# A new order of the four engine loops in a fused attention and feed-forward kernel

## What was changed

All four engines get a new loop. The functions are cut finer (one bank, one half, one gelu at a time) and their calls are put in another order. On TensorE the first half of the output projection goes ahead of the next query projections, the second key projection goes from ahead of the scores to behind them, the mask goes ahead of the previous feed-forward's last product, and the two value projections stand apart. On ScalarE one of the two value copies moves between the gelus, the load of the table for the exponential moves to behind the first copy of the transposed output, and the last key copies stand directly together. The feed-forward's small products and its output get banks of their own (the gates stay in a bank of the scores, the other half of W1's product moves out of it), and each wait names only what last used the bank. The products of W1 with the layernorm's bias are made once for all layers in the prologue; W1 of layers 1 to 5 is loaded early into the frames of v for this, and these are cleared after it. Of the four loops only the new lines are shown, in the order of GpSimd, ScalarE, TensorE and VectorE; the old ones stand in the kernel above.

```diff
-GATE_BANK, A_BANK, CEN_BANK, Y2_BANK = 4, 5, 6, 7
-BC_COL, VAR_COL, Y2_COL, BIAS_COL = 128, 0, 128, 256
+GATE_BANK, A_BANK, Y2_BANK, Y_BANK, CEN_BANK, SPREAD_BANK, NORM_BANK = 4, 7, 7, 6, 6, 6, 5
+CEN_COL, BC_COL, Y_COL, Y2_COL = 0, 128, 256, 384
+VAR_COL, BIAS_BANK, BIAS_COL = BC_COL, 7, 0
...
+        w1_early = [w1[0][:, :]] + [vf[:, :, :, :].rearrange("p a w n -> p (a w n)")[:, 2 * DI * j:2 * DI * j + 2 * DI] for j in range(LAYERS - 1)]
...
-            sp.wait_ge(cleared, 1)
+            for L in range(1, LAYERS):
+                sp.dma_start(w1_early[L], w1_d[L * P:L * P + P, :]).then_inc(in_w1_early, 16)
+            sp.wait_ge(frames_cleared, 1)
...
+            pool.wait_ge(f_bsum, 1)
+            pool.memset(vf[:, :, :, :], 0.0).then_inc(frames_cleared, 1)
+            def weights(g):
+                if live(g + 1) and g == FIRST_TILE[TILES[g + 1][0]] and TILES[g][0] + 1 < LAYERS:
+                    tables(TILES[g][0] + 1)
+                if g - 1 in SPLIT_STEP:
+                    weights_low(*SPLIT_STEP[g - 1])
+            for g in range(-1, G + 1):
+                if live(g + 1):
+                    add_halves(g + 1, 0, 0)
+                    add_halves(g + 1, 0, 1)
+                if live(g - 1):
+                    ffn_inv_deviation(g - 1)
+                    ffn_diagonal(g - 1)
+                if live(g + 1):
+                    fold_squares(g + 1)
+                    add_halves(g + 1, 1, 0)
+                    add_halves(g + 1, 1, 1)
+                    unit(g + 1, 0)
+                    unit(g + 1, 1)
+                weights(g)
...
+            for g in range(-3, G):
+                if live(g + 2):
                     square(g + 2, 3)
+                    evac_v(g + 2, 0)
+                if live(g + 1):
                     probabilities(g + 1)
+                if live(g):
                     load_table(ACT.Gelu, g)
+                if live(g + 1):
                     evac_p(g + 1, 0)
+                if live(g):
+                    ffn_gelu(g, 0)
+                if live(g + 2):
+                    evac_v(g + 2, 1)
+                if live(g):
+                    ffn_gelu(g, 1)
+                    ffn_gelu(g, 2)
+                weights(g)
+                if live(g + 1):
                     evac_p(g + 1, 1)
+                if live(g + 2):
+                    carry_k(g + 2)
+                if live(g + 1):
+                    evac_o(g + 1, 0)
+                if live(g):
+                    load_table(ACT.Exp, g)
+                if live(g + 3):
+                    square(g + 3, 0)
+                if live(g + 1):
+                    evac_o(g + 1, 1)
+                if live(g + 3):
+                    square(g + 3, 1)
+                if live(g + 2):
+                    evac_q(g + 2, 0)
+                    evac_q(g + 2, 1)
+                if live(g + 3):
+                    square(g + 3, 2)
+                if live(g + 2):
+                    evac_k(g + 2, 0, 0)
+                    evac_k(g + 2, 0, 1)
+                    evac_k(g + 2, 1, 0)
+                    evac_k(g + 2, 1, 1)
+                if live(g + 1):
+                    ffn_square(g + 1)
+                    ffn_scale(g + 1)
...
+            pe.wait_ge(in_w1_early, 16 * (LAYERS - 1))
+            pe.wait_ge(in_w1[0], 16)
+            pe.wait_ge(in_prm, 16)
+            pe.wait_ge(v_copied, GROUPS)
+            for L in range(LAYERS):
+                for h in range(2):
+                    for k in range(3):
+                        i, c0 = BIAS_COL + 6 * L + 3 * h + k, DI * h + P * k
+                        mm = pe.matmul(ps[0:KT[k], BIAS_BANK, i:i + 1], w1_early[L][:, c0:c0 + KT[k]], prm[:, L, L_B:L_B + 1], start=True, stop=True)
+            mm.then_inc(f_bsum, 1)
...
+            def project(g, c):
+                pe.wait_ge(xs_low, g + 1)
+                pe.wait_ge(w_low, PARTS * TILES[g][0] + 1 + c // 2)
+                if c == 0:
+                    if g >= 2:
+                        pe.wait_ge(o_normed, 2 * g - 3)
+                    elif g >= 1:
+                        pe.wait_ge(rotated, 4 * g - 1)
+                elif c == 1:
+                    if g >= 2:
+                        pe.wait_ge(o_normed, 2 * g - 2)
+                    elif g >= 1:
+                        pe.wait_ge(rotated, 4 * g)
+                elif c == 2:
+                    pe.wait_ge(rotated, 4 * g + 1)
+                elif c == 3:
+                    pe.wait_ge(rotated, 4 * g + 2)
+                elif c == 4:
+                    if g >= 1:
+                        pe.wait_ge(k_evac, 4 * g - 2)
+                elif c == 5:
+                    if g >= 1:
+                        pe.wait_ge(k_evac, 4 * g)
                 cols = slice(c * 512, c * 512 + 512)
                 for i, (x, w) in enumerate(((0, wlo), (1, whi), (0, whi))):
                     mm = pe.matmul(ps[:, (QK_BANK + V_BANK)[c], :], xs[:, g % 2, x, :], w[TILES[g][0] % 2][:, cols], start=(i == 0), stop=(i == 2))
+                mm.then_inc(qk_projected if c < 4 else v_projected, 1)
...
+            def ffn_gates(g, b):
                 L = TILES[g][0]
                 pe.wait_ge(f_xn, g + 1)
+                if L:
+                    pe.wait_ge(in_w1[L % 2], 16 * (L // 2) + 16)
+                if b == 0:
+                    if g >= 1:
+                        pe.wait_ge(f_x, 2 * g)
+                elif b == 1:
+                    if g + 1 < G:
+                        pe.wait_ge(shifted, g + 2)
+                    elif g >= 1:
+                        pe.wait_ge(f_gelu, 3 * g)
+                    else:
+                        pe.wait_ge(shifted, g + 1)
+                first, bank, done = ((0, A_BANK, f_a), (DI, GATE_BANK, f_gate))[b]
+                for k in range(3):
+                    mm = pe.matmul(ps[0:KT[k], bank, k * P:k * P + P], w1[L % 2][:, first + P * k:first + P * k + KT[k]], fxn[:, :], start=True, stop=True)
+                mm.then_inc(done, 1)
...
+            for g in range(-3, G):
+                if live(g + 1):
+                    transpose_q(g + 1, 0)
+                    transpose_q(g + 1, 1)
+                if live(g + 2):
+                    project(g + 2, 2)
+                if live(g + 1):
                     transpose_k(g + 1, 0)
                     transpose_k(g + 1, 1)
+                if live(g):
+                    project_o(g, 1)
+                if live(g + 1):
+                    scores(g + 1, 0)
+                if live(g):
                     ffn_centre(g)
+                if live(g + 1):
+                    scores(g + 1, 1)
+                if live(g):
                     ffn_variance(g)
+                if live(g + 2):
+                    project(g + 2, 3)
+                    project(g + 2, 4)
+                if live(g):
                     ffn_spread(g)
+                if live(g + 2):
+                    project(g + 2, 5)
+                if live(g + 1):
+                    transpose_p(g + 1, 0)
+                if live(g):
+                    ffn_gates(g, 1)
+                    ffn_gates(g, 0)
+                if live(g + 1):
+                    values(g + 1, 0)
+                    transpose_p(g + 1, 1)
+                if live(g + 2):
+                    mask_scores(g + 2)
+                if live(g):
+                    ffn_out(g)
+                if live(g + 1):
+                    transpose_o(g + 1, 0)
+                    values(g + 1, 1)
+                    project_o(g + 1, 0)
+                if live(g + 3):
+                    project(g + 3, 0)
+                if live(g + 1):
+                    transpose_o(g + 1, 1)
+                if live(g + 3):
+                    project(g + 3, 1)
...
             for g in range(-2, G + 1):
+                if live(g):
+                    row_sums(g)
                     inv_sums(g)
+                if live(g + 1):
+                    square_sums(g + 1)
+                if live(g - 1):
+                    ffn_gated(g - 1, 0)
+                if live(g + 1):
+                    guard_sums(g + 1)
+                if live(g - 1):
+                    ffn_gated(g - 1, 1)
+                if live(g + 1):
+                    inv_norms(g + 1, 0)
+                if live(g - 1):
+                    ffn_gated(g - 1, 2)
+                if live(g):
                     output(g, 0)
+                if live(g + 1):
+                    inv_norms(g + 1, 1)
+                    inv_norms(g + 1, 2)
+                    inv_norms(g + 1, 3)
+                if live(g - 1):
+                    ffn_add_x(g - 1)
+                if live(g + 1):
+                    inv_norms(g + 1, 4)
+                    inv_norms(g + 1, 5)
+                if live(g + 2):
                     round_x(g + 2)
+                if live(g + 1):
+                    inv_norms(g + 1, 6)
+                    inv_norms(g + 1, 7)
+                if live(g + 2):
                     rest_of_x(g + 2)
+                if live(g):
```

(175 more changed lines are left out.)

274 lines of the change are left out of this document (56 added, 218 removed).

## The computation

```python
# x: (1, 2048, 128) float32
h = layernorm(x) * (1 + ca) + sa
x = x + ga * quaternion_memory(h)        # the prologue of the kernel
h = layernorm(x) * (1 + cb) + sb
# then six layers on h, DIM 128, 16 heads of 64, windows of 32 tokens:
for i in range(6):
    # attention on shift_tokens(h)
    q, k, v = split(shift_tokens(h) @ Wqkv[i])
    q, k = l2norm(q) * qs[i], l2norm(k) * ksc[i]
    q, k = rotary(q), rotary(k)                       # xPos scales, cos and sin
    out = local_attention(q, k, v)                    # own and previous window, softmax
    h = out @ Wo[i] + h
    # feed-forward on shift_tokens(h)
    xn = layernorm(shift_tokens(h)) * g[i] + bln[i]
    a, gate = split(xn @ W1[i] + b1[i])               # 341 each
    h = (a * gelu(gate)) @ W2[i] + b2[i] + h
x = x + gb * h
```

## The kernel as it stood

| | |
|---|---|
| time, median of 3 runs | 521.66 us (521.58 to 521.85) |
| time of the profiled execution | 520.66 us |
| span of its slowest core | 518.4 us (cores: 513.0 to 518.5 us) |
| TensorE matmul busy | 405.6 us, 78% |
| VectorE busy | 370.7 us, 72% |
| ScalarE busy | 321.0 us, 62% |
| GpSimd busy | 319.7 us, 62% |
| chain that ended last, by engine | PE 54%, DVE 17%, ACT 14%, issue 9%, DMA 2% |

### Profiler output for the unedited kernel

One profiled execution on the slowest core, in us unless ns is written; L12 is line 12 of the kernel. 1 busy time (PEld: TensorE's weight loads), 2 busy tenths in 40 slices (PEclk: granted clock), 3 DMA queues, 4 the chain that ended last, 5 costly groups with the idle time before them and its releaser, 6 DMA issues.

```text
span 518.4 us, 12160 instructions; the slowest of 8 cores (513.0 to 518.5 us)
## 1 busy us (share of the span) xinstructions
PE 405.6 (78%) x4595; PEld 338.2 (65%) x4595; DVE 370.7 (72%) x828; ACT 321.0 (62%) x592; POOL 319.7 (62%) x227
## 2 busy tenths in 40 slices
PE   2637126479888899898899898897988988988785
PEld 2425014358677688687778776786877877777674
DVE  4589953685886876967868868768779678678442
ACT  2540013366785796786886867966967857768541
POOL 4075302557775767787677967777767976576300
PEclk9887655698999999999999999999999999999985
DMA  7910005514335233553254553336431641341300
GB/s 171 276 66 1 0 0 169 157 52 113 108 98 117 85 87 83 175 136 100 85 123 121 163 128 101 105 82 195 133 83 60 163 109 43 83 118 47 82 2 16
DMA packets 24057, 52.29 MB, mean 101 GB/s; under 512 B 2720, under 2 KB 6816, under 8 KB 24000
## 3 DMA queue, kind: packets, MB, share of 16 engines
q1 hardware_dynamic: 24000, 51.51, 36.6%
HBM read 40.69 MB, written 10.81 MB: 99 GB/s over the span
## 4 chain that ended last, share of the span: by engine, by line
PE 54%; DVE 17%; ACT 14%; issue 9%; DMA 2%; POOL 1%; SPq 1%; DVEq 0%; ACTq 0%; POOLq 0%
PE ps L658 17%; PE ps L685 11%; PE ps L720 7%; PE ps L757 7%; ACT L506 4%; ACT pr L510 3%; PE ps L741 2%; PE ps L808 2%; ACT vs L487 2%; DMA tr<-in_x 2%; PE ps L710 2%; DVE fg L1129 2%; PE ps L776 1%; DVE rn L880 1%; ACT fg L537 1%
## 5 line engine op out<-in xcount | busy, mean ns | idle before, releaser
L1041 DVE TENSOR_TENSOR tr<-ps,tabl 128x1024 f32<-128x1024 f32 x80 | 96.0, 1219 | 75.9 <-ACT sq L481 75.9
L357 POOL TENSOR_TENSOR u<-tr 128x512 f32<-128x512 f32 x80 | 100.3, 1275 | 33.8 <-DVE tr L1041 32.7
L370 POOL TENSOR_TENSOR u<-u,rn 128x1024 f32<-128x1024 f32 x40 | 75.3, 1903 | 54.7 <-DVE rn L887 54.7
L658 PE MATMUL ps<-whi,xs 128*128 128x512 f32 x240 | 78.9, 411 | 0.0
L521 ACT ACTIVATE od<-ps 128x512 f32<-128x512 f32 x40 | 23.9, 598 | 84.0 <-PE ps L685 84.0
L658 PE MATMUL ps<-wlo,xs 128*128 128x512 f32 x120 | 58.2, 485 | 18.6 <-issue 12.4
L502 ACT ACTIVATE kT<-ps 64x512 f32<-64x512 f32 x80 | 47.2, 590 | 15.1 <-PE ps L685 14.1
L658 PEld LDWEIGHTS ps<-whi,xs 128*128 128x128 f32 x240 | 47.9, 200 | 7.1
L481 ACT ACTIVATE sq<-ps 128x512 f32<-128x512 f32 x80 | 45.9, 599 | 9.8 <-PE ps L658 8.4
L741 PE MATMUL ps<-vf,pT 128*32 128x128 f32 x1280 | 43.0, 275 | 10.1 <-ACT pT L515 10.1
L363 POOL TENSOR_TENSOR sq<-sq 128x1024 f32<-128x1024 f32 x20 | 47.4, 2369 | 5.2 <-ACT sq L481 5.2
(11 more groups left out here) (170 smaller groups left out, 852.3 us busy)
## 6 DMA issues: line engine op xcount, KB each, us to landing
vf<-v_scratch SPq DMA_DIRECT2D x80, 256.0 KB, 5.1
v_scratch<-vs SPq DMA_DIRECT2D x20, 512.0 KB, 2.6
wraw<-in_wqkv SPq DMA_DIRECT2D x18, 512.0 KB, 3.9
wo<-in_wo SPq DMA_DIRECT2D x6, 512.0 KB, 7.3
w<-in_w SPq DMA_DIRECT2D x6, 341.0 KB, 7.7
w<-in_w SPq DMA_DIRECT2D x6, 192.0 KB, 7.7
tr<-in_x SPq DMA_DIRECT2D x3, 256.0 KB, 10.1
scl<-in_scl SPq DMA_DIRECT2D x1, 768.0 KB, 12.5
```

The lines of the kernel that those rows point to most:

```text
L357: pool.tensor_tensor(uh[:, j, :, :, lo], th[:, j, :, 0, :, lo], th[:, j, :, 1, :, hi], ALU.add).then_inc(added, 1)
L370: pool.tensor_tensor(x, x, rn[:, g % 2, j * H:(j + 1) * H].unsqueeze(2).broadcast_to([P, H, DH]), ALU.mult).then_inc(done, 1)
L658: mm = pe.matmul(ps[:, (QK_BANK + V_BANK)[c], :], xs[:, g % 2, x, :], w[TILES[g][0] % 2][:, cols], start=(i == 0), stop=(i == 2))
L1041: v.tensor_tensor(tr[:, c, :, :].rearrange("p s (h d) -> p s h d", d=DH), q, cs, ALU.mult).then_inc(rotated, 1)
```

## Measured

Run time went down by 2.4%.

| | before | after |
|---|---|---|
| time, median | 521.7 us | 509.44 us |
| ratio to before (95% interval) | | 0.9763 (0.9744 to 0.9782) |
| span of the profiled core | 518.4 us | 506.7 us |
| TensorE matmul busy | 405.6 us, 78% | 422.7 us, 83% |
| VectorE busy | 370.7 us, 72% | 381.4 us, 75% |

The centring product of the feed-forward occurs once a step on TensorE, so its start times give the steps. The 18 steps took 362.0 to 362.3 us before and 349.8 to 350.1 us after on each of the eight cores. TensorE stays at the full granted clock in these steps (1.00 in the windows, the level of 2.4 GHz). One of the four runs of the changed kernel took 521.28 us, with the cores of one die at a lower granted clock (0.86 to 0.89, where the others had 0.92 to 0.93), and the ratio leaves it out.

A forecast was written before the change was run, and what follows sets the result against it. No engine fills the 19.96 us step; TensorE's full stretch and its waits bound it. 1.8 us earlier exponential, less 0.6 for a value copy and 0.3 reserve, gives 19.1 us; 16 us over about 18 steps: 506 us, range 494 to 520.

The forecast's parts named there:

- the full stretch: Steady loop, first query projection to last value projection: TensorE busy 11.27 of 11.34 us; 2.5 us of work was to leave it.
- That work put into a wait costs TensorE nothing further: Steady loop: work taken from ahead of the exponential is done in TensorE's waits, with no added TensorE time counted.
- The exponential 1.8 us earlier: Each step: exponential begins some 1.8 us earlier instead of 2.5, because of the table load and ScalarE's unbroken work.
- 0.6 us given back for the value copy: Each step: a value copy between the gelus on ScalarE costs 0.6 us, leaving a gain of 1.2 us.
- 0.3 us kept in reserve: Each step: 0.3 us left for waits not seen, taking a step to 19.1 us against 19.96.
- the biases lie where engines are idle and count nothing: Bias products: they lie where the engines concerned are idle, so nothing was counted for them.
- 18 equal steps: Steady loop: the gain, 19.1 us against 19.96, was applied over about 18 full steps, 16 us in all.
- The later clearing counts nothing: Later clearing of the frames of v: it lies where the engine concerned is idle, so nothing was counted.
- ScalarE's queue becomes the ring: Slower case: table load delays squares, rotations and VectorE's queued work; 0.6 us more in 18 steps, 532 us; chance slower 0.17.
- the distance to the exponential sets the step: Steady loop: a shorter stretch ahead of the exponential, with 2.5 us of TensorE work removed, was to shorten each step.

## Looking back

### Why the prediction was right in the time, and wrong in what makes it up

The prediction was 506 us, in a range of 494 to 520, from one mechanism: work leaves the full stretch ahead of the exponential and fills TensorE's waits, which makes each of 18 steps 0.9 us shorter. The time was 509.44 us against 521.7, a ratio of 0.9763 (0.9744 to 0.9782).

The main cause of the outcome, as the runs settle it: TensorE waits less in each of the 18 steps, which took 350.0 us instead of 362.2, and both the new parts (own banks, narrower waits, biases taken out of the loop) and the new order of the loops bring this. With these parts but the old order, and with ScalarE's scaling placed as in the new one, the 18 steps took 355.1 us: 7.1 us came with the parts, 5.1 us with the order. The whole kernel took 516.56 us there, ratio 0.9919 (0.9894 to 0.9944), so of the time 4.2 us came with the parts and 8.1 us with the order, which also shortens what lies ahead of these steps and behind them, by 3.0 us on the mean of the eight cores. What the order does is also shown by single moves: with one key projection alone put back ahead of the scores the changed kernel took 518.37 us (0.9931), with half of the output projection alone put back 514.51 us (0.9859). The new order without the parts was not run, so the split holds for this sequence alone.

- **Work moves out of the full stretch into the waits: right.** From the first query projection to the exponential a step took 11.86 us before (300.39 to 312.25) and 10.57 us after (295.52 to 306.09). In the stretch behind it TensorE is busy for 5.27 of 5.63 us, where it was busy for 3.75 of 5.18 us. Its waits for the new x (12.4 us over the loop), for the normalised x (9.4 us) and for the copied probabilities (9.3 us) no longer appear in the 18 steps. On core 7 TensorE idled for 41.3 us of the 18 steps before, 36.4 us with the parts in the old order, and 20.9 us in the changed kernel.
- **That work put into a wait costs TensorE nothing further: wrong.** The sum has no term for it. The order removed 15.5 us of that idle time and gained 5.1 us, since TensorE was recorded busy for 329.1 us instead of 318.6 us with the same products. The scores, cut into halves, went from 35.2 to 39.2 us, the transposes of the probabilities from 18.7 to 23.3 us. Why is not shown.
- **The exponential 1.8 us earlier, 0.6 us given back for the value copy, 0.3 us kept in reserve: the sum near, by luck.** It began 1.29 us earlier, the stretch from it to the feed-forward's last product grew by 0.73 us (4.66 to 5.39), and the return to the next query projection shrank by 0.24 us (3.44 to 3.20). That makes 0.80 us, against 0.9 us forecast: the exponential came earlier by 0.5 us less than forecast, and the reserve for unseen waits turned out a gain. The second key projection, put at 0.80 us, takes 0.70 us in the trace of before.
- **That all of this comes from the order: wrong.** A plain step fell from 19.96 to 19.13 us, but to 19.72 us already with the new parts in the old order. The order brought 0.59 us of it, and over the 18 steps 5.1 us where 16 were forecast. The statement that the biases lie where engines are idle and count nothing was one step that failed: before, a step with the bias products took 20.42 us (326.56 to 346.98), a plain one 19.97 us, and those products stood in the chain (`339.64 1.33 PE ps L776 x12`). That is about 0.45 us in each of the five steps that begin a layer; how the rest of the 7.1 us in 18 steps splits between the banks, the waits and the moved scaling was not tried and stays open.
- **18 equal steps: wrong.** Four steps stayed at 20.4 us, as long as the longest before. In them GpSimd makes the next layer's rotary tables (2.37 us) and a third of its low weights (2.36 us) ahead of the diagonal that TensorE waits for. With the tables cut to a corner these steps vanished, the 18 steps took 345.0 instead of 350.0 us, and the kernel 502.77 us (0.9655).
- **The later clearing counts nothing: wrong by 2.5 us.** Placed behind the bias products, it ran beside VectorE's statistics and normalisation and held an operation of 0.17 us for up to 3.5 us on some cores, and the slowest core gives the time. With the clearing begun behind VectorE's normalisation, where VectorE waits anyway, the kernel took 506.94 us (0.9722), close to the predicted 506.
- **The fear that ScalarE's queue becomes the ring: it did not.** The table load does stand ahead of the squares, and from the first output copy to the last key copy ScalarE has 8.7 us with few gaps (312.86 to 321.54). But TensorE's matmuls waited only 1.1 us for key copies in the whole run. A table load cost 1.28 us and no more: ahead of the gelus the exponential ended at 307.15, and the next operation began at 308.46. The Trainium skill, "ScalarE: Activation LUTs", section "What ACT_TABLE_LOAD costs", gives the same 1283 ns but adds a drain, for about 2.66 us in all; here the 1.31 us between the two operations decides.
- **That the distance to the exponential sets the step: wrong after the change.** Before, the chain of work that ended last ran through the exponential in all 18 steps; in the changed kernel it does so in one, and in the other 17 it runs through GpSimd's diagonal, in most of them from the scores over VectorE's maximum and variance. With the parts in the old order it already ran through the diagonal in all 18. TensorE's largest wait is now for that diagonal, 13.3 us in 18 steps; with the key projection put back it rose to 22.9 us, while the transposes of the probabilities waited for nothing. So that projection pays behind the scores because it fills the feed-forward's variance chain, where the prediction had it shorten the way to the exponential.

That the time came within 3.4 us of the forecast is luck. The 18 steps, for which 16 us were forecast, gave 12.2 us, and more than half of these came from the parts that were counted as nothing; the four GpSimd steps kept 5.0 us back. Outside them, on the mean of the eight cores, the first projection began 1.9 us later, the way from it to the first of these steps became 2.5 us shorter, and the end 0.2 us longer. With the clearing moved, 2.5 of the 3.4 us to the forecast are gone.

### What to carry to other kernels

Where several engines run their own loops, list what TensorE waits for in one step and put products whose data are long ready right there; the place of one product of 0.70 us was worth 9 us over the kernel. Such prices hold in the order in which they are measured: the two single moves put back cost 8.9 and 5.1 us, more together than the 8.1 us between the old order and the new. Do not count a filled wait at its full length: 15.5 us of idle time less gave 5.1 us. Price a move on each chain that runs through the gap (here GpSimd's diagonal, not the exponential), and count the steps with extra work on a side engine by themselves. Work that is moved "where the engine is idle" is to be looked at from the other engines: the clearing cost GpSimd nothing and VectorE up to 3.5 us.

### What the runs showed of the hardware

A clearing of 128x4096 elements on GpSimd (3.51 us) held a VectorE operation on four columns (tensor_scalar) from 0.17 us to 2.86 us on core 7 and to 3.53 us on core 6. On core 4 it held two on 128 columns (2.60 us instead of 0.60), but not the scalar_tensor_tensor and tensor_tensor operations just ahead of them (0.16 us each). On cores 1, 2 and 5 of the same execution, where it began later, nothing was held. The eight cores' 18 steps agreed within 0.3 us in each kernel, so what differed between cores lay in the prologue and at the end.

With the old order and without the moved scaling TensorE idled for 3.16 us ahead of the variance product in one step. The granted clock in the scores behind it was 0.52, the level of 1.2 GHz, and 64 products took 3.47 us instead of the 1.95 us that they took at 1.00.
